# Column loads of 16 rows for tap matrices, image loads ahead of the expert weights, the last expert row spread by TensorE, and 22 warm-up matmuls

## The edit

The tap table is laid out by tap column, with one row more (always zero) behind the seven columns. A load takes one column offset of the matrices for 16 channels: 8 table rows times 2 halves are 16 outer rows, 64 partitions of 2,170 bytes; before it was 10 outer rows, 40 partitions of 4,346 bytes. There are 64 loads as before, into two buffers of 16 channels instead of four of 8. The partition order is changed to match. The image loads stand ahead of expert weights in the queue, taps have maxima and scales of their own, those of the weights come at steps 7 to 9. The last row of the expert weights is loaded once and spread over the partitions by TensorE, not by a broadcast load. Before the third stage 22 instead of 42 filler matmuls run.

```diff
-    TB = 4
-    WG = 2
-    GW = BW // WG
-    RUN = GW * CH * ROW - (SH - 1)
+    TC = 16
+    TCHUNKS = C // TC
+    TB = 2
+    LINE = TC * ROW
+    RUN = LINE - (SH - 1)
+    TROWS = KS + 1
...
-        tbl = nc.dram_tensor("tap_table", [CHUNKS, NS, JT, CH, ROW], f16).ap()
+        tbl = nc.dram_tensor("tap_table", [TCHUNKS, TROWS, NS, TC, ROW], f16).ap()
...
-        FILLERS, GAP_FILLERS, COLD_GROUPS = 42, 4, 3
+        FILLERS, GAP_FILLERS, COLD_GROUPS = 22, 4, 3
...
             for k, src in enumerate((gate_B_kernel, B_kernel, gate_A_kernel, A_kernel)):
                 sp.dma_start(kraw[:, k], src).then_inc(kernels_in, 16)
-            ln_load(3)
+            for k in range(3, XB):
+                ln_load(k)
+            def table_store(n):
+                for s in range(NS):
+                    src = table[n * TC:(n + 1) * TC, s].rearrange("p j n i -> p j (n i)")
+                    sp.dma_start(tbl[n, :, s].rearrange("j c x -> c j x"), src).then_inc(table_out, 16)
+            def toep_load(n, w):
+                wait_from_one(sp, conv_done, (n - TB + 1) * TC // CH)
+                src = bass.AP(tensor=tbl.tensor, offset=n * TROWS * NS * LINE, ap=[[LINE, TROWS * NS], [1, SH], [1, RUN]])
+                dst = toep[(J0 - w) * BH:(J0 - w + TROWS) * BH, n % TB, w]
+                sp.dma_start(dst.rearrange("p c x -> p (c x)")[:, 0:RUN], src).then_inc(toep_in[n % TB], 16)
+            ln_load(XB)
+            for k in range(XB + 1, LN_STEPS):
+                ln_load(k)
+                if k == XB + 1:
+                    sp.dma_start(cx, xcorner.rearrange("(t p) c -> p t c", t=2)).then_inc(corner_in, 16)
             sp.dma_start(we_raw, expert_w.rearrange("e d c -> d e c")).then_inc(maxima_in, 16)
             sp.dma_start(rw_raw, router_w).then_inc(maxima_in, 16)
             sp.dma_start(eb_raw[0:E], expert_b).then_inc(maxima_in, 16)
+            sp.dma_start(wrow[:, :, :], bass.AP(tensor=expert_w.tensor, offset=(C - 1) * C,
+                                                ap=[[E * C * C, 1], [C * C, E], [1, C]])).then_inc(rows_in, 16)
+            sp.dma_start(rwrow[:, :], ...)
+            sp.wait_ge(table_ready, 2 * NS)
+            for n in range(TCHUNKS):
+                table_store(n)
+            sp.wait_ge(table_out, 16 * NS * TCHUNKS)
+            sp.wait_ge(toep_zero, TB)
+            for n in range(TB * BW):
+                toep_load(*divmod(n, BW))
             sp.dma_start(w_raw, W_out).then_inc(weights_in, 16)
...
+            sp.wait_ge(abs_ready, 2)
+            sp.dma_start(we_raw[C - 1:C]..., expert_b ...).then_inc(bias_in, 16)
+            for n in range(TB * BW, TCHUNKS * BW):
+                toep_load(*divmod(n, BW))
-            for p0, p1 in ((0, 112), (112, C - 1)):
-                sp.dma_start(wlast[p0:p1], bass.AP(tensor=expert_w.tensor, offset=(C - 1) * C,
-                                                   ap=[[0, p1 - p0], [C * C, E], [1, C]])).then_inc(rows_in, 16)
...
# VectorE
-            pieces = {1: largest_weights, 2: largest_of_all, 3: powers_of_two, 4: table_of_taps,
-                      6: corner_moments, 9: corner_apply}
+            pieces = {0: largest_taps, 1: largest_tap, 2: tap_scales, 3: table_of_taps, 6: corner_moments,
+                      7: largest_weights, 8: largest_weight, 9: weight_scales, 10: corner_apply}
...
# TensorE
+            def spread_rows():
+                p.wait_ge(rows_in, 16 * NL_IN)
+                p.wait_ge(scales_ready, 2)
+                for k in range(2):
+                    p.matmul(PS[:, 1 + k], but_last[:, :], wrow[:, k * E // 2:(k + 1) * E // 2].rearrange("p e c -> p (e c)"),
+                             start=True, stop=True)
+                p.matmul(PM[:, ROUTER_ROW:ROUTER_ROW + E], onesf[0:1, :], rwrow[:, :], start=True, stop=True)\
+                 .then_inc(rows_spread, 1)
             for rb in range(RB - 1):
                 turn_odd(rb)
+                if rb == WEIGHTS_AFTER:      # 5
+                    maxima(1)
+                if rb == ROWS_AFTER:         # 7
+                    spread_rows()
...
# ScalarE, behind the last steps of the image
+            a.wait_ge(rows_spread, 1)
+            a.activation(wlast[:, :, :], PS[:, 1:3].rearrange("p k (e c) -> p (k e) c", c=C), ACT.Copy).then_inc(rows_kept, 1)
+            a.activation(rwlast[:, :], PM[:, ROUTER_ROW:ROUTER_ROW + E], ACT.Copy).then_inc(rows_kept, 1)
```

More of the change, by code:

```diff
@@ L63, in metaformer_half_image @@
     NS = BH // SH
-    JT, IT = HALO_W + BW - 1, NU + SH - 1
+    IT = NU + SH - 1
     CELL = 4
     ROW = IT * CELL
-    J0, I0 = JT - HALO_W, BH - 1
+    J0, I0 = BW - 1, BH - 1
     CH = 8
     CHUNKS = C // CH
-    TB = 4
-    WG = 2
-    GW = BW // WG
-    RUN = GW * CH * ROW - (SH - 1)
+    TC = 16
[4 more added lines that the diff above has]
+    TROWS = KS + 1
     PN = CH * NPX
@@ L96, in metaformer_half_image @@
         XE = sb("XE", [KP, C, 2, EDGE], f16)
-        toep = sb("toep", [KP, TB, BW, CH, ROW], f16)
+        toep = sb("toep", [KP, TB, BW, TC, ROW], f16)
         hs = sb("hs", [128, C, NPX], f32)
@@ L130, in metaformer_half_image @@
         wk = work[:, :]
-        table = wk[:, 0:NS * JT * ROW // 2].bitcast(f16).rearrange("p (s j n i) -> p s j n i", s=NS, j=JT, n=CELL)
-        at = NS * JT * ROW // 2
+        table = wk[:, 0:NS * TROWS * ROW // 2].bitcast(f16).rearrange("p (s j n i) -> p s j n i", s=NS, j=TROWS, n=CELL)
+        at = NS * TROWS * ROW // 2
         cx = wk[0:CORNER_HALF, at:at + 2 * C].rearrange("p (t c) -> p t c", t=2)
@@ L171, in metaformer_half_image @@
         rwlast = sb("rwlast", [128, E], f32)
+        wrow, rwrow = wlast[0:1], rwlast[0:1]
+        but_last = sb("but_last", [1, C], f32)
         rb4 = sb("rb4", [128, R, E], f32)
@@ L180, in metaformer_half_image @@
         w_abs = sb("w_abs", [128, NSC], f32)
-        colmax = sb("colmax", [NSC, 1], f32)
-        diag5 = sb("diag5", [NSC, NSC], f32)
+        NK = EW
+        colmax = sb("colmax", [NSC, 2], f32)
+        diags = sb("diags", [NSC, NSC], f32)
         pw2 = sb("pw2", [128, NSC], f32)
@@ L236, in metaformer_half_image @@
         rows_in = sem("rows_in")
-        rows_zero = sem("rows_zero")
+        bias_in = sem("bias_in")
+        rows_spread = sem("rows_spread")
+        rows_kept = sem("rows_kept")
         corner_in = sem("corner_in")
@@ L262, in metaformer_half_image @@
         table_out = sem("table_out")
-        zeros_out = sem("zeros_out")
         x_in = [sem(f"x_in{i}") for i in range(XB)]
@@ L337, in wait_from_one @@
                 eng.wait_ge(s, value)
-        NW_IN, NM_IN, NL_IN = 3, 3, 4
+        NW_IN, NM_IN, NL_IN = 3, 3, 2
+        MAX_ROW, MAX_ALL, ROUTER_ROW = (0, 256), (128, 384), 400
+        GROUPS = (slice(0, NK), slice(NK, NSC))
         CORNER_STEPS = [q for q in range(Q) if q * R // BH > BW - 1 - KS]
@@ L345, in metaformer_half_image @@
         SETUP_STEPS = 7
+        WEIGHTS_AFTER, ROWS_AFTER = 5, 7
         QB = 4
@@ L477, in _ @@
+            sp.dma_start(rwrow[:, :], bass.AP(tensor=router_w.tensor, offset=(C - 1) * E, ap=[[E, 1], [1, E]]))\
+              .then_inc(rows_in, 16)
+            sp.wait_ge(table_ready, 2 * NS)
+            for n in range(TCHUNKS):
+                table_store(n)
+            sp.wait_ge(table_out, 16 * NS * TCHUNKS)
             sp.wait_ge(toep_zero, TB)
[L478 to L481, removed]
+            for n in range(TB * BW):
+                toep_load(*divmod(n, BW))
@@ L482, in _ @@
             sp.dma_start(w_raw, W_out).then_inc(weights_in, 16)
-            ln_load(XB + 1)
             sp.dma_start(brd, bass.AP(tensor=b_out.tensor, offset=0, ap=[[0, 128], [1, C]])).then_inc(weights_in, 16)
[L486 to L489, removed]
-            for p0, p1 in ((0, 112), (112, C - 1)):
-                sp.dma_start(wlast[p0:p1], bass.AP(tensor=expert_w.tensor, offset=(C - 1) * C,
-                                                   ap=[[0, p1 - p0], [C * C, E], [1, C]])).then_inc(rows_in, 16)
@@ L493, in _ @@
-            sp.dma_start(rwlast[:, :], bass.AP(tensor=router_w.tensor, offset=(C - 1) * E, ap=[[0, 128], [1, E]]))\
-              .then_inc(rows_in, 16)
             rb_src = bass.AP(tensor=router_b.tensor, offset=0, ap=[[0, 128], [0, R], [1, E]])
             sp.dma_start(rb4[:, :, :], rb_src).then_inc(weights_in, 16)
[L497 to L506, removed]
+            sp.wait_ge(abs_ready, 2)
+            sp.dma_start(we_raw[C - 1:C].rearrange("p e c -> p (e c)"),
+                         bass.AP(tensor=expert_b.tensor, offset=0, ap=[[E * C, 1], [1, E * C]])).then_inc(bias_in, 16)
+            for n in range(TB * BW, TCHUNKS * BW):
+                toep_load(*divmod(n, BW))
@@ L538, in _ @@
             g.wait_ge(consts, 4)
[L539 to L543, removed]
+            for k, m0, size, k0 in ((0, 0, BW, BW), (1, BW, EDGE_W, 0), (2, BW, EDGE_W, EDGE_W)):
+                part_of = perm[:, k, m0 * BH:(m0 + size) * BH]
```

(82 more changed lines are left out.)

## The computation

```python
# x: (4, 128, 128, 128) = batch, height, width, channels; kernels (C, 7, 7)
def layer(x):
    x = x + conv_part(ln(x, eps=1e-6))
    t = x.reshape(4, 128 * 128, 128)
    return t + experts(ln(t, eps=1e-5))

def conv_part(x):                    # circular 7x7 convolutions per channel, by FFT
    gate_A = sigmoid(conv(gate_A_kernel, x))
    gate_B = sigmoid(conv(gate_B_kernel, x))
    a_t = spatial(A_kernel) * gate_A          # is zero outside a 7x7 corner
    b_t = conv(B_kernel, x) * gate_B
    # 8 steps of h = sigmoid(-a_t) * h + sigmoid(a_t) * (softplus(b_t) + 1e-6)
    return h @ W_out + b_out

def experts(x):                      # 8 experts, the top 2 of each token
    p, i = top_k(softmax(x @ router_w + router_b), 2)
    return sum_k((p / sum(p))_k * (x @ expert_w[i_k] + expert_b[i_k]))
```

## The kernel as it stood

| | before |
|---|---|
| median of 3 runs | 281.55 us (280.87 to 283.39) |
| profiled execution | 281.67 us |
| its span, the slowest core | 279.8 us |
| busy: TensorE, VectorE, ScalarE, GpSimd | 77%, 77%, 73%, 62% |
| granted TensorE clock, whole span | 0.978 |
| granted clock from 40 to 50 us | 0.55 |
| VectorE idle ahead of its statistics (L1024), for image loads | 9.0 us in four waits, the longest 4.5 |
| DMA share from 85 to 106 us | 0.61, 192 GB/s |
| TensorE, permutation to first tap matmul (L1317) | ends at 66.8 us |

### One profiled run, no edit

The page is one execution under the profiler, slowest core; times in us unless marked ns, Lnnn a source line. Parts: engine busy times, 40 slices in busy tenths (PEclk is TensorE's granted clock), DMA queues, the critical chain, the costliest instruction groups (busy, mean ns, idle before and its releaser), DMA issues.

```text
span 279.8 us, 8114 instructions; the slowest of 8 cores (276.8 to 279.8 us)
## 1 busy us (share of the span) xinstructions
PE 215.9 (77%) x1979; PEld 149.8 (54%) x1979; DVE 214.2 (77%) x890; ACT 204.3 (73%) x544; POOL 173.1 (62%) x372
## 2 busy tenths in 40 slices
PE   0002846667998888999978999999999997778771
PEld 0001312235998788945876676666766663344440
DVE  2679879983337764742688999999999999989765
ACT  2197976893275667583698999989999988865663
POOL 8952111419999935310122678877798788778783
PEclk9999975999999999999999999999999999999998
DMA  6985531362466566159100011001111111000112
GB/s 141 278 254 123 109 102 25 110 216 76 136 217 213 188 174 227 56 152 374 77 2 4 1 40 42 37 2 41 39 41 40 41 40 40 37 6 37 39 41 75
DMA packets 14410, 27.22 MB, mean 97 GB/s; under 512 B 4773, under 2 KB 7515, under 8 KB 14364
## 3 DMA queue, kind: packets, MB, share of 16 engines
q1 hardware_dynamic: 14364, 26.70, 30.9%
HBM read 21.77 MB, written 4.93 MB: 95 GB/s over the span
## 4 chain that ended last, share of the span: by engine, by line
PE 42%; DVE 18%; issue 12%; SPq 11%; DMA 11%; ACT 3%; DVEq 1%; POOL 0%; ACTq 0%; POOLq 0%
PE PS L1317 8%; DMA hs<-xb 8%; SPq L475 7%; DVE work L1228 6%; PE PS L1391 6%; PE PS L1393 5%; PE PS L1392 5%; PE PS L1400 4%; PE PS L1345 3%; DMA toep<-tap_table 3%; PE PS L1327 2%; PE PS L1354 2%; DVE stats L1024 2%; DVE stats L1157 1%; DVE XN L1174 1%
## 5 line engine op out<-in xcount | busy, mean ns | idle before, releaser
L897 ACT ACTIVATE work<-PS,wsel 128x128 f32<-128x128 f32 x256 | 79.3, 382 | 14.3 <-PE PS L1393 13.5
L1228 DVE SCALAR_TENSOR_TENSOR work<-PS,wsel,work 128x128 f32<-128x128 f32 x192 | 65.1, 341 | 9.6 <-PE PS L1393 3.4
L1391 PE MATMUL PS<-weh,XN 128*128 128x384 f16 (+1 forms) x128 | 44.9, 351 | 10.7 <-DVE work L1228 5.4
L1317 PE MATMUL PS<-toep,XN 128*128 128x112 f16 x768 | 48.0, 224 | 6.2 <-DMA toep<-tap_table 4.4
L1317 PEld LDWEIGHTS PS<-toep,XN 128*128 128x128 f16 x768 | 46.9, 98 | 7.5 <-issue 7.5
L1393 PE MATMUL PS<-weh,XN 128*128 128x384 f16 (+1 forms) x128 | 45.0, 352 | 0.0
L1392 PE MATMUL PS<-wel,XN 128*128 128x384 f16 (+1 forms) x128 | 45.0, 351 | 0.0
L684 POOL TENSOR_TENSOR work<-work 128x512 f32<-128x512 f32 x31 | 39.5, 1274 | 3.4 <-ACT work L897 3.3
L915 ACT ACTIVATE work<-XN,nmr,rstd 128x127 f32<-128x127 f32 x64 | 28.7, 526 | 0.0
L1391 PEld LDWEIGHTS PS<-weh,XN 128*128 128x128 f16 x128 | 12.4, 97 | 28.8 <-issue 23.9
L1285 PE MATMUL PS<-XN,perm 128*128 128x512 f16 x36 | 17.2, 477 | 12.6 <-DVE XN L1068 6.0
(11 more groups left out here) (156 smaller groups left out, 563.5 us busy)
## 6 DMA issues: line engine op xcount, KB each, us to landing
toep<-tap_table SPq DMA_DIRECT2D x64, 169.8 KB
hs<-xb SPq DMA_DIRECT2D x9, 512.0 KB, 7.7
XN<-xt SPq DMA_DIRECT2D x8, 512.0 KB, 9.3
y<-work SPq DMA_DIRECT2D x15, 256.0 KB, 2.0
raw<-expert_w SPq DMA_DIRECT2D x1, 512.0 KB
tap_table<-toep SPq DMA_DIRECT2D x2, 238.0 KB, 4.3
wlast<-expert_w SPq DMA_DIRECT2D x1, 448.0 KB
hs<-xb SPq DMA_DIRECT2D x1, 320.0 KB, 3.4
```

Of the source, the lines that this page charges most:

```text
L897: ins = a.activation(ys[:, r, e * C:(e + 1) * C], PY[2 * (r % 2) + 1][:, e * C:(e + 1) * C], ACT.Copy, scale=wsel[:, n % TD, r, DV + e:DV ...
L1228: v.scalar_tensor_tensor(out=acc[:, n % OD, r], in0=PY[2 * (r % 2)][:, e * C:(e + 1) * C], scalar=wsel[:, n % TD, r, e:e + 1], in1=acc[:, ...
L1317: ins = p.matmul(into[:, :, :, lo:hi], XN[:, c, xl, s * WB:s * WB + NBLK], taps[:, :, :, u:u + hi - lo, wl], start=t == 0, stop=t == len(t ...
L1391: p.matmul(bank, hi, wh[s], start=True, stop=False)
```

## Timing with the edit

Change in run time: +2.4%.

The changed kernel is slower: 288.5 us median of 4 runs (287.68 to 292.25) against 281.21 us before (median of 4), a ratio of 1.024 with a 95% interval of 1.015 to 1.033. The forecast was 272.9 us.

A forecast was written before the change was run, and what follows sets the result against it. The prediction took image load and normalization, column sums on TensorE and the hand-over to the projection as bounds; gains of 3.5 + 3 + 2.2 = 8.7 us brought 281.55 to 272.9 us, range 267.5 to 279.5.

The forecast's parts named there:

- The tap stage gives 3 of its 5.2 us of waits back: Column sums on TensorE: 16-row loads of 139 instead of 174 KB recover 3 us of 5.2 us waiting for taps.
- The prediction's case for the other side: Column sums: two buffers cannot hide eight loads, stage grows 2.4 us, kernel about 285 us; slower by over 1%: 0.07.
- Sixteen outer rows use all DMA engines: Column loads: 10 outer rows kept the DMA share near 0.61; 16 rows should use all sixteen engines.
- The projection can start 2.2 us earlier with 22 fillers: Hand-over to the projection: with 22 instead of 42 fillers ScalarE becomes the limit, 2.2 us less.
- Image loads ahead bring the sums forward by 3 to 4 us: Setup: earlier image loads and split maxima gain some 4 us, the second pair of maxima gives about 1 back.
- All 768 matmuls want 47.3 us: Column sums: at 61.6 ns each, 768 matmuls want 47.3 us; the stage lasted 52.5, so 5.2 us are waits.

## Review

### Why the prediction was wrong

The main cause of the slowdown is the handover of the tap matrices to TensorE in the second stage, which computes the convolutions (the tap stage). Instead of four buffers of 8 channels there are two of 16, so a reload can start only when 16 channels are done, and has just one other group, 5.9 us of matmuls, to hide behind. On a core read closely it took 8.8 us from the release of a buffer to the landing of its last load: 5.0 us to the start of the eighth issue and 3.85 us from there. TensorE waited about 3 us behind each pair of groups, three times, and behind two of these waits its granted clock fell to 1.2 GHz, which stretched the following blocks of 192 matmuls from 11.7 to 13.2 us. The stage went from 50.9 to 59.1 us on that core; in a kernel with the same loads and the spread of the expert row placed earlier, whose profiled execution took 286.96 us, it lasted 55.6 to 57.6 us on the eight cores, some 5 us more than the 50.8 to 52.5 us of the kernel before. With the old loads and buffers put back into the changed kernel it took 281.86 us, the time of the kernel before; with nothing but the coarse handover put into the kernel before, that kernel took 300.3 us, 6.5% more. "Perfetto Trace Analysis" of the Trainium skill, section Optimization Strategy, says that the same gap coming again on the engine that should be saturated can mean that there is not enough on-chip memory for the next tile, by the number of buffers or the size of tiles; this trace agrees, with waits of 3.4, 2.6 and 3.1 us.

Step by step:

- *The tap stage gives 3 of its 5.2 us of waits back, as sixteen engines carry 139 instead of 174 KB a load.* This is the step that failed: instead of 3 us less, the stage took 8.3 us more on the core read closely, and some 5 us more in the kernel with the earlier spread. The step counted loads as a stream, by rate, where they come in bundles bound to the release of a buffer. The prediction's case for the other side, which did count a bundle of eight loads, came near in kind (two buffers cannot hide it) but put the stage at 2.4 us more, which is what its figures give for one wait (6.3 + 2 - 5.9), and there are three. It held the issue at 0.74 us (0.55 was measured) and the landing at 2 us behind the last issue (2.8 to 4.1 was measured), and had no fallen clock in the stage. Its distance of 0.79 us from load to load is not the mean of the line it was read from either: 64 issues from 49.5 to 109.1 us are 0.95 us apart.
- *Sixteen outer rows use all DMA engines.* Right, and of little use. The DMA share before was 0.61 to 0.62 during the loads, which is 10 of 16, and "DMA: Bandwidth & Descriptors" of the Trainium skill, section Rules for kernel authors, says that an outermost dimension below 16 confines a DMA to at most as many engines as its size; the trace agrees. But 1 MB of the new loads took more engine time than 1 MB of the old, so that of the 20% fewer bytes about 5% of engine time was left as gain (below). Spread over sixteen engines instead of ten, a load still kept each of them busy for only 0.51 us instead of 0.87, as an estimate from the same figures; what limited the new loads was the wait for a free buffer.
- *The projection can start 2.2 us earlier with 22 fillers, when ScalarE is free.* Right: the copy of hT by ScalarE came 7.5 us behind the first filler instead of 9.9. With the fillers alone changed the kernel took 279.6 instead of 281.84 us, ratio 0.989 (0.980 to 0.998): 4.2 us less ahead of the first transpose of h, 2 us back in the following steps, and 1.2 us more back on the three cores whose clock fell there. In the changed kernel the clock fell there on six of the eight cores, with the old loads put back on four, and a core where it fell kept less than 1 us of the 4.2.
- *Image loads ahead bring the sums forward by 3 to 4 us.* Mis-sized: 1.1 us on the core read closely, and over the eight cores the tap stage began at 64.6 to 69.3 us, before at 65.4 to 67.8. VectorE had little room left: from 30 to 50 us it was busy 16.8 of 20 us before and 19.0 after. The new spread of the last expert row stood 2.0 us in TensorE's order ahead of the last permutation, and 3.9 us on a core at 1.2 GHz; moved ahead it gave no gain that shows in the kernel's time (287.04 us). In the two cores that had 20 us of their setup at 1.2 GHz the stage began at 69 us, later than before.
- *All 768 matmuls want 47.3 us.* Right: with the reloads left out they took 46.3 us without a wait. That kernel still took 281.3 us, far from the 272.9 of the forecast, though no reload could delay it. Its first transpose of h came 7.5 us behind the first filler instead of 4.9, for want of h, which ScalarE and VectorE make, and five of its eight cores had spans 3.4 us or more longer than the other three, with more time at 1.2 GHz in the setup and behind that transpose. The forecast's sum had no term for either.

The sum of the parts: loads and buffers explain the 2.4%, since without them the rest comes out at a ratio of 0.999 (0.995 to 1.003). That the rest does not show the 2.2 us of the fillers fits the clock, which on some cores is low for longer in the setup; which part of the change makes it so was not told apart. A third buffer of 16 channels, the direct cure, was not tried: as the kernel stands it does not fit into the on-chip memory beside the rest. Nor were 16-row loads with a finer handover.

### What to carry to other kernels

When a load is made larger and the buffers fewer for the same bytes, price the bundle of loads that the release of one buffer sets free: all its issues, plus the landing of the last one, against the work that the remaining buffers hold. If that work is shorter, the engine waits at every turn, however low the mean load of the DMA queue is. Four buffers of half the size can be worth more than better-shaped transfers, and a wait of some microseconds on TensorE may be followed by matmuls at half the clock, so it costs more than its length.

### What the hardware showed that was not expected

- The issue of a load on the queue of SyncE took 0.740 us with 10 outer rows (40 pieces of 4,346 bytes), 0.546 us with 16 (64 pieces of 2,170 bytes) and 0.547 us with 16 and half the bytes (64 pieces of 1,084). More pieces were cheaper to issue, and halving the bytes changed nothing; whether it is the number of outer rows that counts was not tested by itself.
- Engine time per byte rose with the new loads. In the row of the first queue (packets, MB, share of 16 engines) the kernel before with the coarse handover, core 1 from 72 to 137 us, has

```profile
q1 hardware_dynamic: 2400, 8.35, 39.8%
```

the kernel with the new loads and the early spread, core 2 from 73 to 118 us,

```profile
q1 hardware_dynamic: 3840, 6.67, 54.4%
```

and the kernel with half the bytes in each reload, the same stretch,

```profile
q1 hardware_dynamic: 3840, 3.33, 27.7%
```

  Share times stretch times 16, over the megabytes: 50, 59 and 60 us of engine time per MB. Pieces of 1,084 bytes were as good per byte as those of 2,170, so the size of a piece does not explain the step from 50; that more engines draw from the same memory at once would, and was not tested.
- The length of a wait did not decide whether the matmuls behind it ran at 1.2 GHz. In the changed kernel a wait of 3.4 us was followed by slow ones (7.42 us for 96 that take 5.93), and so was one of 2.2 us on another core (13.17 us for 192 that take 11.67), while one of 3.3 us on a third was followed by 192 matmuls in 11.79 us. With half the bytes in each reload, and waits of up to 2.2 us, the whole stage kept 2.4 GHz on all cores.
